# Transposing attention probabilities in 32x32 blocks on VectorE in a vision-transformer layer

**Profiler page.** One profiled execution on the slowest core, in us unless ns is written; L12 is line 12 of the kernel. 1 busy time (PEld: TensorE's weight loads), 2 busy tenths in 40 slices (PEclk: granted clock), 3 DMA queues, 4 the chain that ended last, 5 costly groups with the idle time before them and its releaser, 6 DMA issues.

```text
span 117.4 us, 3544 instructions
## 1 busy us (share of the span) xinstructions
PE 110.3 (94%) x1381; PEld 93.1 (79%) x1381; DVE 78.3 (67%) x167; ACT 63.6 (54%) x159; POOL 39.9 (34%) x64
## 2 busy tenths in 40 slices
PE   6999999999999999999999893999799999999990
PEld 4788899989898778787777682897587888888970
DVE  4704576598443976594999992936696989149542
ACT  0460326429442866877876362477347398669620
POOL 8576120779000250000094061090340544223420
PEclk9999999999999999999999999589999999999999
DMA  2999999110003564326203544200000011001312
GB/s 84 313 331 399 396 394 337 50 45 0 0 6 106 167 178 147 74 60 200 74 33 106 152 109 67 32 14 6 0 0 6 0 47 45 6 0 47 134 45 89
DMA packets 13241, 12.62 MB, mean 107 GB/s; under 512 B 5672, under 2 KB 10664, under 8 KB 13224
## 3 DMA queue, kind: packets, MB, share of 16 engines
q1 hardware_dynamic: 13224, 12.39, 33.4%
HBM read 10.02 MB, written 2.36 MB: 105 GB/s over the span
## 4 chain that ended last, share of the span: by engine, by line
PE 88%; DVE 6%; issue 4%
PE psum L778 45%; PE psum L804 9%; PE psum L787 5%; PE psum L798 4%; PE psum L811 4%; PE psum L939 3%; PE psum L857 3%; PE psum L847 3%; PE psum L836 2%; PE psum L867 2%; PE psum L907 2%; DVE normed L612 2%; PE psum L826 1%; DVE row_max L662 1%; PE psum L884 1%
## 5 line engine op out<-in xcount | busy, mean ns | idle before, releaser
L557 POOL TENSOR_SCALAR var_eps<-moments 128x1 f32<-128x1 f32 x18 | 5.3, 292 | 60.5 <-DVE moments L602 60.3
L778 PE MATMUL psum<-w,y 128*128 128x256 f32 x72 | 19.5, 395 | 0.0
L778 PE MATMUL psum<-y,w 128*128 128x256 f32 (+1 forms) x80 | 17.5, 362 | 0.0
L778 PEld LDWEIGHTS psum<-y,w 128*128 128x128 f32 x80 | 13.8, 190 | 1.9 <-issue 0.4
L778 PEld LDWEIGHTS psum<-w,y 128*128 128x128 f32 x72 | 13.0, 197 | 1.4
L612 DVE TENSOR_SCALAR normed<-h,moments,rstd 128x256 f32<-128x256 f32 x18 | 12.1, 674 | 1.9 <-POOL rstd L560 1.7
L804 PE MATMUL psum<-tok_parts,pix_parts 128*128 128x256 f32 x90 | 12.3, 290 | 0.0
L732 DVE SCALAR_TENSOR_TENSOR mixed<-y,one_less_mu,mixed 128x256 f32<-128x256 f32 (+1 forms) x20 | 9.9, 537 | 3.4 <-ACT mixed L522 3.4
L629 DVE TENSOR_TENSOR h<-psum,tok_bias 128x256 f32<-128x256 f32 x9 | 3.7, 417 | 12.6 <-PE psum L804 5.5
L560 POOL TENSOR_TENSOR rstd<-var_eps,power 128x1 f32<-128x1 f32 x18 | 11.5, 639 | 1.5
L804 PEld LDWEIGHTS psum<-tok_parts,pix_parts 128*128 128x128 f32 x90 | 11.3, 191 | 0.2
(11 more groups left out here) (82 smaller groups left out, 211.6 us busy)
## 6 DMA issues: line engine op xcount, KB each, us to landing
pix<-patches SPq DMA_DIRECT2D x7, 384.0 KB, 6.4
v_rest<-v_far SPq DMA_DIRECT2D x18, 128.0 KB
start<-first SPq DMA_DIRECT2D x6, 256.0 KB, 4.6
v_far<-v_near SPq DMA_DIRECT2D x9, 128.0 KB, 2.1
out<-h SPq DMA_DIRECT2D x9, 128.0 KB, 1.7
vb<-v_far SPq DMA_DIRECT2D x32, 32.0 KB, 2.1
w<-w_k SPq DMA_DIRECT2D x1, 256.0 KB, 6.1
w<-w_q SPq DMA_DIRECT2D x1, 256.0 KB, 5.9
```

The costliest lines, as they stand in the source:

```text
L557: nc.gpsimd.tensor_scalar(var_eps[:, which, t:t + 1], moments[:, which, t, 1:2], LN_EPS, None, ALU.add).then_inc(eps_added[which], 1)
L778: last = nc.tensor.matmul(result, stationary(f), moving(f), start=f == 0, stop=f == FC - 1)
```

**Timings so far.**

| what | value |
|---|---|
| median of 3 runs | 118.46 us (118.39 to 119.24) |
| the profiled execution's own time | 119.17 us |
| its span in the trace | 117.4 us |
| TensorE busy | 110.3 us (94%) |
| TensorE weight load busy | 93.1 us (79%) |
| VectorE busy | 78.3 us (67%) |
| ScalarE busy | 63.6 us (54%) |
| GpSimd busy | 39.9 us (34%) |

**Computes.**

```python
h = patches @ W.T + b                         # (32, 36, 768) -> (32, 36, 256)
y = layernorm(h)
q, k, v = y @ Wq.T + bq, y @ Wk.T + bk, y @ Wv.T + bv     # 16 heads of 16
s = where(causal, q @ k.T / sqrt(16), -inf)
h = h + (softmax(s) @ v) @ Wo.T + bo
y = layernorm(h)
y_prev = y shifted by one token, zero first
xr, xk = mu_r*y + (1-mu_r)*y_prev, mu_k*y + (1-mu_k)*y_prev
out = h + sigmoid(xr @ Wr.T) * (square(relu(xk @ Wk.T)) @ Wv.T)
```

**Change tried.**

- The probabilities are divided by their row sums on GpSimd (`even`), transposed inside every 32x32 block by VectorE (`turn`), and used from SBUF by TensorE without a copy.
- v stays in SBUF as it leaves its product (`v_all`); the attention product of a group is 32 parts of 32 rows x 32 columns of v by 64 columns (two heads x 32 queries). The four images of the group write four PSUM banks, 2 to 5, and the result already has channels in rows.
- Each part computes both heads of a pair for both halves of the rows; two masked passes, one on ScalarE (`first_heads`) and one on VectorE (`attention`), keep the halves that belong together.
- The block-diagonal copy of v, its DMA loads and its two memsets are gone. v still goes to DRAM and back for the rest.
- The second norm moves from VectorE to ScalarE, with one more small GpSimd instruction per tile; the product of the rest's queries with their mask is cut into eight pieces on GpSimd.
- All lists of places and the table of banks are new.

```diff
 ScalarE
-                    nc.scalar.activation(pT[:, g % 2], home("transpose", g).rearrange("p (s n) -> p s n", s=SETS),
-                                         ACT.Copy).then_inc(pT_ready, 1)
...
+                if kind == "first_heads":
+                    act.wait_ge(attended, g + 1)
                     for c in range(FC):
+                        last = nc.scalar.activation(attn_home(g)[:, c], heads_of_pairs(0)[:, c], ACT.Identity,
+                                                    bias=bv[:, c:c + 1], scale=pair_mask[:, 0:1])
+                    last.then_inc(first_ready, 1)
...
+            def normalise(which, t):
+                act.wait_ge(shift_ready[which], t + 1)
+                if t >= 2:
+                    act.wait_ge(norm_transposed[which], t - 1)
+                nc.scalar.activation(normed[:, which, t % 2], h[:, t], ACT.Identity, bias=mean_out[:, which, t:t + 1],
+                                     scale=rstd[:, which, t:t + 1]).then_inc(normed_ready[which], 1)
 GpSimd
+                if which == 1:
+                    nc.gpsimd.tensor_scalar(mean_out[:, which, t:t + 1], moments[:, which, t, 0:1], rstd[:, which, t:t + 1], -1.0,
+                                            ALU.mult, ALU.mult).then_inc(shift_ready[which], 1)
...
+                if kind == "even":
+                    pool.wait_ge(inv_ready, g + 1)
+                    nc.gpsimd.tensor_tensor(probs[:, g % 3], probs[:, g % 3],
+                                            row_inv[:, g % 2].unsqueeze(2).to_broadcast([P, HEADS, HEADQ]),
+                                            ALU.mult).then_inc(even_ready, 1)
 VectorE
+                if kind == "turn":
+                    dve.wait_ge(even_ready, g + 1)
+                    if g >= 2:
+                        dve.wait_ge(attended, g - 1)
+                    nc.vector.transpose(pT[:, g % 2].rearrange("p h q -> p (h q)"),
+                                        probs[:, g % 3].rearrange("p h k -> p (h k)")).then_inc(pT_ready, 1)
...
-                if kind == "shares":
+                if kind == "attention":
+                    dve.wait_ge(first_ready, g + 1)
                     for c in range(FC):
+                        last = nc.vector.scalar_tensor_tensor(attn_home(g)[:, c], heads_of_pairs(1)[:, c], pair_mask[:, 1:2],
+                                                              attn_home(g)[:, c], ALU.mult, ALU.add)
+                    last.then_inc(attn_ready, 1)
 TensorE
-            def transpose_probs(g):
-            def turn(g):
             def attend(g):
-                b = claim("attend", (g,), (shared, g + 1))
+                b = claim_all("attend", (g,), (attn_ready, g + 1))
                 pe.wait_ge(pT_ready, g + 1)
-                pe.wait_ge(v_loaded[g], 16 * QUAD)
-                for n in range(SETS):
-                    for s in range(GB):
-                        last = nc.tensor.matmul(b[s * HEADQ:(s + 1) * HEADQ, n * HALF:(n + 1) * HALF],
-                                                pT[:, g % 2, n, s * HEADQ:(s + 1) * HEADQ],
-                                                vb[:, g * GB + s, :, n], start=True, stop=True,
-                                                tile_position=(0, s * HEADQ), skip_group_check=True)
+                pe.wait_ge(v_ready, g + 1)
+                for c in range(FC):
+                    for x in range(GB):
+                        pair = (x // 2 * FC + c) * QUAD + x % 2 * PAIR
+                        for s in range(GB):
+                            rows = slice(s * HEADQ, (s + 1) * HEADQ)
+                            last = nc.tensor.matmul(b[s][x * HEADQ:(x + 1) * HEADQ, c * HALF:(c + 1) * HALF],
+                                                    v_all[rows, g, c * P + x * HEADQ:c * P + (x + 1) * HEADQ],
+                                                    pT[rows, g % 2, pair:pair + PAIR].rearrange("p h q -> p (h q)"),
+                                                    start=True, stop=True, tile_position=(s * HEADQ, x * HEADQ),
+                                                    skip_group_check=True)
 banks
-                "transpose": [3, 5, 6, 2, 3, 5, 3, 7],
-                "attend": [4, 4, 5, 6, 4, 7, 7, 4],
-                "turn": [5, 7, 2, 3, 5, 2, 2, 4],
-                "o": [5, 4, 6, 4, 6, 2, 7, 3, 5],
+                "attend": [(2, 3, 4, 5), (2, 3, 4, 5), (2, 3, 4, 5), (2, 3, 4, 5), (2, 3, 4, 5), (2, 3, 4, 5), (2,
+            3, 4, 5), (2, 3, 4, 5)],
+                "o": [4, 7, 6, 6, 6, 6, 6, 2, 7],
```

More of the change, by code:

```diff
@@ L29 @@
 SETS = HEADS // QUAD
+PAIR = HEADQ // HEAD_DIM
 LIN = ((0, 1), (2, 3), (4, 5), (6, 7), (8,))
@@ L33 @@
 KM_RING = 2
-V_RING = 3
 GATE_RING = 4
-CONSTS = P + HEADQ + QUAD + OCT + SEQ + P + HEADQ
+CONSTS = P + HEADQ + QUAD + OCT + SEQ + PAIR + P + HEADQ
 W_TOK_PARTS = 3
@@ L45 @@
 EARLY_OUT = 7
+ATTEND = 2
 INPUTS = ["first", "patches", "w_k", "w_q", "w_v", "w_o", "w_fk", "w_r", "w_fv",
@@ L59, in pieces @@
                                       "out")}
-    every |= {kind: groups for kind in ("score", "scores", "exp", "sums", "shares", "transpose", "probs", "attend",
-                                        "turn", "attention", "v_in")}
+    every |= {kind: groups for kind in ("score", "scores", "exp", "sums", "even", "turn", "attend", "first_heads",
+                                        "attention")}
     every |= {kind: linear for kind in ("q", "k")}
@@ L66, in pieces @@
     every |= {"km": [(u,) for u in range(len(LIN) - 1)], "km_last": [(u,) for u in range(len(LIN) - 1)]}
-    every |= {kind: [()] for kind in ("constants", "zero_mix", "rest_q", "rest_score", "rest_scores", "rest_exp",
+    every |= {kind: [()] for kind in ("constants", "zero_mix", "rest_score", "rest_scores", "rest_exp",
                                       "rest_sums", "rest_select", "rest_tokens", "rest_turn", "rest_attention")}
     every["rest_v_in"] = tiles
+    every["rest_q"] = groups
     every |= {kind: [(n,) for n in range(2)] for kind in ("rest_transpose", "rest_probs", "rest_attend")}
@@ L76 @@
                 "tok_split": [0],
-                "pixels": [1, 2, 4, 5, 8],
[4 rows of a table removed]
[L82 to L94, removed]
+                "pixels": [1, 2, 3, 6, 10],
[4 rows of a table added]
+                "km_last": [13, 21, 35, 42],
+                "exp": [17, 27, 30, 38, 46, 51, 56, 66],
+                "first_heads": [39, 49, 54, 58, 67, 71, 77, 82],
+                "norm2": [55, 60, 72, 74, 83, 88, 97, 101, 112],
+                "y2": [59, 63, 73, 78, 90, 91, 99, 104, 116],
+                "rest_exp": [61],
+                "rest_probs": [64, 69],
+                "scale": [65, 68, 79, 87, 92, 94, 105, 106, 117, 119],
+                "fk": [70, 76, 85, 86, 102, 103, 110, 113, 121, 122],
+                "square": [75, 84, 89, 96, 107, 108, 114, 115, 123, 124],
+                "r": [80, 81, 93, 95, 109, 111, 118, 120, 125],
+                "rest_tokens": [98],
+                "rest_attention": [100],
     },
@@ L97 @@
                 "tok_split": [0],
[L98 to L103, removed]
+                "rstd1": [1, 2, 3, 4, 5, 6, 7, 8, 9],
+                "even": [10, 12, 17, 18, 31, 32, 33, 36],
+                "residual": [11, 13, 14, 15, 16, 19, 37, 40, 45],
@@ L104 @@
+                "zero_mix": [20],
+                "rest_q": [21, 22, 23, 24, 25, 26, 27, 28],
+                "rstd2": [29, 30, 34, 35, 38, 39, 41, 43, 46],
+                "early_out": [42, 44, 47, 48, 49, 50, 51],
     },
     "vector": {
[3 rows of a table removed]
[L109 to L114, removed]
@@ L115 @@
-                "shares": [46, 51, 63, 66, 69, 76, 85, 94],
[4 rows of a table removed]
[L120 to L125, removed]
[3 rows of a table added]
+                "pixels": [6, 9, 15, 23, 29],
+                "norm1": [8, 13, 21, 24, 28, 35, 42, 44, 46],
+                "constants": [25],
@@ new lines @@
+                "km": [26, 36, 49, 57],
+                "scores": [33, 41, 47, 52, 54, 58, 62, 65],
+                "sums": [45, 48, 51, 56, 64, 72, 76, 85],
+                "turn": [50, 53, 60, 69, 78, 79, 90, 94],
+                "attention": [55, 63, 71, 74, 84, 88, 95, 99],
[3 rows of a table added]
+                "rest_scores": [73],
+                "sum": [81, 86, 98, 104, 114, 116, 119, 121, 124, 125],
+                "rest_sums": [102],
+                "rest_mask": [105, 106, 108, 110],
+                "fv": [109, 112, 115, 122, 123, 126, 127, 128, 130],
@@ L126 @@
+                "late_out": [129, 131],
     },
     "tensor": {
-                "embed": [0, 1, 2, 3, 4, 6, 9, 17, 23],
[4 rows of a table removed]
[L133 to L146, removed]
+                "embed": [0, 1, 2, 3, 4, 6, 14, 16, 21],
[4 rows of a table added]
+                "score": [17, 23, 29, 36, 40, 45, 50, 54],
+                "attend": [39, 51, 58, 60, 67, 70, 75, 79],
@@ new lines @@
+                "o": [47, 57, 62, 66, 71, 74, 80, 84, 99],
```

(133 more changed lines are left out.)

43 lines of the change are left out of this document (5 added, 38 removed), and 45 rows, old and new, of the table PLAN.

**Forecast.** The prediction took TensorE to bound the kernel, with 88% of the chain of waits. From 118.5 us it took 8.9 us of transposes and added 2.8 us of waiting: 112.4 us, from 109.0 to 117.0.

**Effect.** Faster: a run takes 3.8% less time than it did.

The changed kernel takes 115.05 us as the median of four runs, against 118.6 us for the kernel before, also of four; two of the changed kernel's four (115.87 and 118.35 us, the latter at a granted clock of 0.971) are left out of the comparison as disturbed, and 114.14 and 114.22 us stay. The ratio is 0.9618, with a 95% interval from 0.9553 to 0.9683: 4.5 us faster. The profiled execution took 114.22 us, and its span is 112.4 us against 117.4.

What follows compares the result with a forecast made beforehand.

Steps and rivals of the forecast that it cites:

- What falls away on that path: 32 transposes of probabilities (5.3 us) and 16 of attention (3.6 us), 8.9 us in all.: On TensorE's chain of waits: removing the transposes of probabilities and attention was claimed to save 8.9 us.
- I put the finer tiling at no change: TensorE's attention products: claimed to stay 256 matmuls with 64 moving columns, about 21 ns each, so no change in time.
- Each group holds four banks ... 2.8 us: Attention groups: longer road from scores and four banks held through evictions, 0.35 us of TensorE waiting for each of eight.
- The way to slower that was named: Attention: waits make gaps; clock at 0.8 through 30 us costs 6 us, doubled waiting 5.6 us: 121 us; slower chance 0.15.
- the other engines do not become the limit: VectorE, ScalarE and GpSimd, busy 67%, 54% and 34% before: VectorE's work about even after, none becomes the limit.

**Why the prediction was right, and on which wrong steps.**

Forecast were 112.4 us, from 109 to 117, and a faster kernel; measured was a gain of 4.5 us (ratio 0.9618, 0.9553 to 0.9683), to 114.2 us in the two runs compared and 115.05 us as the median of all four. Direction and range held, and so did the mechanism that less work on TensorE shortens the kernel. That the sum came out near is luck, since its errors cancelled: TensorE's work (its busy time after the start, counted at the upper clock) fell by 2.9 us where 8.9 was forecast, its waiting fell by 0.9 us where 2.8 us more was forecast, and in the profiles a gain of 1.7 us from the clock, which was not in it at all, came on top.

**The main cause.** TensorE sets the time of this kernel, and after the start it has 2.9 us less work (94.2 to 91.3 us). The 48 transposes that left it are worth 5.2 us: with 48 transposes put back into the changed kernel, the time rose from 114.2 to 120.4 us, and TensorE's work in the trace by 5.2 us, 0.108 us each (the other 0.9 us is a longer start). They were put back in rows of six, and not at the places of the removed ones, so the price is that of 48 transposes and not quite of these 48. The finer attention products took 1.7 us back: in the chain of waits a group of them took 0.79 us after and 0.58 before, eight times. That leaves 0.6 us more work than these two make. The chain shows where such time can lie: eight records of a projection take 1.92 us right behind small matmuls and 1.73 elsewhere, and without the transposes more projections stand there; no run tests this.

**The second cause, which nothing in the prediction named as a gain, and which is only in part shown.** In the profiled execution of the kernel before, TensorE stood still for 1.87 us in the middle of an attention group, and right behind it ran for 3.8 us at a granted clock of 0.55, which cost 1.7 us: the lower of its two levels, 1.2 GHz, for most of that stretch. In the profiled execution of the changed kernel the longest such gap is 1.00 us, and the clock stays at the upper level, 2.4 GHz; with the smaller gaps (0.9 us in all) that is 2.6 us. The load of v into diagonal blocks by many small DMA packets has a part in it: with v loaded in one piece (which leaves out the building of the blocks), and all else of the kernel before kept, the clock stayed whole in all four runs, where it fell in six of seven of the kernel before, and the kernel took 116.75 us, 1.9 us less. How the load does this is open: the gap fell only to 1.48 us. And 1.7 us is what the fall cost in one execution, not in each: the one run of the kernel before with the clock whole took 118.19 us, only 0.5 us under the median, while with the transposes put back the one run in which it fell took as long as the others (120.37 us). Nor is the changed kernel free of it: the clock was 0.971 in one of its four runs, which took 118.35 us.

**The step that failed: "What falls away on that path: 32 transposes of probabilities (5.3 us) and 16 of attention (3.6 us), 8.9 us in all."** These were the busy times of two groups in the list of groups, and they are not what leaves TensorE when the group goes. A matmul of 128x128 lasts 273 ns from start to modelled end but lets the next one begin after 0.108 us; a group's busy time counts its last matmul to the end, though other work already runs beneath it. The busy times of all groups of TensorE by shape add up to 127 us in the kernel before, where TensorE is busy 110.3. The chain of waits was nearer: four transposes in 0.44 us, so 48 in 5.3 us; with them put back, they took 5.2 us.

The Trainium skill says in Perfetto Trace Analysis, section Identifying the Most-Contended Engine, that the busy share of matmuls is a poor measure of how near a kernel comes to the most that the engine can do, since matmuls are pipelined, and has the weight loads' busy share and the share of peak arithmetic looked at instead. As a price of the change neither busy time serves here: the matmuls' busy time fell by 4.8 us (110.3 to 105.5) and the weight loads' by 5.8 us (93.1 to 87.3), where the work fell by 2.9.

**"I put the finer tiling at no change"** was wrong by 1.7 us. The products doubled, from 16 to 32 in each group (256 to 512 records), which could be read from the loops of the diff; the prediction took the 256 matmuls of the new loop for the 256 records of the old one, each product being two records. Each record did get cheaper, 12.3 ns (0.79 us / 64) against 18.1 ns (0.58 us / 32), but not by half. The Trainium skill, TensorEngine Tiling (Array Packing), section Theoretical Speedup, gives up to 16 times for tiles small both ways, as a theoretical bound; here tiles of 32x32 in place of 128x32 made a record 1.5 times as fast.

**"Each group holds four banks ... 2.8 us" of waiting** did not come. TensorE's gaps after the start fell from 3.0 to 2.1 us, and the three of those left that are above 0.2 us wait for no engine that the trace shows. VectorE's block transposes (693 ns), the GpSimd pass (1260 ns) and the two masked passes (453 and 345 ns) are longer in all than the passes that they replace, but TensorE had other pieces of its list to run meanwhile.

**The way to slower that was named, gaps that let the clock fall,** is real in kind, and was there in the kernel before. The changed kernel is not out of its reach: with the second norm back on VectorE the profiled execution fell to half clock behind a gap of 1.26 us, and lost about 1.7 us; with another bank for one embedding it fell twice, behind 1.56 and 1.54 us, and that execution took 118.10 us.

**That the other engines do not become the limit** held: VectorE 66%, ScalarE 59% and GpSimd 44% busy. The second norm's place was worth about 0.9 us of waiting in one profile, and the timed runs do not settle it (with it on VectorE 0.9756, 0.9656 to 0.9856, against 0.9618). The start, 0.5 us later because an embedding shares a PSUM bank with the one before it, was not foreseen; with another bank this wait is gone from the trace, and the time is not distinguishable from that of the changed kernel (median 114.86 us, ratio 0.9639 against 0.9618).

**What to carry to other kernels.**

Price work that leaves a busy TensorE by the chain of waits, or by the start-to-start time of its matmuls, and not by the busy time of its group: here 5.2 us instead of 8.9. Count the matmuls of both versions from the loops when products are cut finer, since only half the price for each makes up for twice the number. And look at the clock row before pricing a change: a single gap of TensorE can cost almost as much again behind its end (here 1.87 us and then 1.7 us), in some executions of a kernel and not in others, so one profile does not price it.

**What the runs showed of the hardware that was not expected.**

TensorE pauses within a run of small matmuls where the program has no wait, and the place depends on the stream of instructions: behind 3 of 32 records in the kernel before (1.87 us), at the same record with v loaded in one piece (1.48 us), behind 19 of 64 in the changed kernel (1.00 us), and elsewhere, behind one of the added transposes, when instructions were added (1.37 us). With the changed kernel's stream kept, it stood behind 19 of 64 again with one bank moved (1.56 us) and with the norm on VectorE (1.26 us). In each of the six traces the pause follows a run of 128 small matmuls (1.24 us), and a packet of 16 KB (0.02 MB) of the instruction queue falls in the same stretch. The DMA queues of the kernel before from 69.0 to 72.7 us, where most of the packets are small ones of v, and of the changed kernel from 62.7 to 65.6 us, where that packet is the only one:

```profile
DMA packets 939, 0.32 MB, mean 87 GB/s; under 512 B 819, under 2 KB 938, under 8 KB 938
...
q8 instruction: 1, 0.02, 1.5%
```

```profile
DMA packets 1, 0.02 MB, mean 6 GB/s; under 512 B 0, under 2 KB 0, under 8 KB 0
...
q8 instruction: 1, 0.02, 2.0%
```

The times of these packets say more. In the kernel before the packet lands at 71.10 us and TensorE goes on at 72.67, 1.57 us later; in the changed kernel it lands at 64.17 and TensorE goes on at 65.54, 1.37 us later. In all six traces, and in the four of them that have a second such pause (0.39 to 1.54 us, in the rest's attention products), TensorE goes on 1.25 to 1.57 us behind the landing of such a packet, however long the pause was.

This fits a wait for the next block of instructions, which small matmuls use up faster than it arrives; it is argued from the places and the times, and no run changes the arrival alone. That other packets make the block later is not shown: it took 0.88 us to land among 938 others in the kernel before, and 0.93 us alone. The Trainium skill, Runtime: NRT & Kernel Launch, section Instruction fetch mechanics, has instructions come in blocks of 16 KiB and calls the cost of crossing a boundary mostly hidden; if these pauses are such boundaries, 1.0 to 1.9 us were not hidden here.

The clock did not follow the length of the last gap alone: it fell behind 1.87 us, with one bank moved behind 1.56 and 1.54 us, and with the norm on VectorE behind 1.26 us (with 0.53 us shortly ahead), and stood behind 1.48, 1.37 and 1.00 us.
